# Decay floors, tanh limits, output scale and normalisation on GpSimd; value sums packed in one bank

**Trace summary.** One profiled execution on the slowest core, in us unless ns is written; L12 is line 12 of the kernel. 1 busy time (PEld: TensorE's weight loads), 2 busy tenths in 40 slices (PEclk: granted clock), 3 DMA queues, 4 the chain that ended last, 5 costly groups with the idle time before them and its releaser, 6 DMA issues. The chain is left out here.

```text
span 289.9 us, 5812 instructions
## 1 busy us (share of the span) xinstructions
PE 227.8 (79%) x2085; PEld 125.7 (43%) x2090; DVE 234.0 (81%) x470; ACT 198.5 (68%) x284; POOL 106.6 (37%) x150
## 2 busy tenths in 40 slices
PE   0097357897685775657989999999999999998994
PEld 0063134543444444423443344444444444347993
DVE  4949996988798998999787698989897888536663
ACT  2539135459888989671546697979797978884562
POOL 6981993000041051473344081726354910100000
PEclk9999959999797996795555899999999999999998
DMA  6960000019004000010100101010111110000111
GB/s 205 393 226 1 0 0 2 0 33 381 20 3 147 1 2 0 22 33 0 30 23 25 30 14 45 20 44 17 42 26 42 29 36 3 3 0 2 36 57 54
DMA packets 12594, 14.87 MB, mean 51 GB/s; under 512 B 2312, under 2 KB 10648, under 8 KB 12568
## 3 DMA queue, kind: packets, MB, share of 16 engines
q1 hardware_dynamic: 12568, 14.52, 15.6%
HBM read 10.17 MB, written 1.05 MB: 39 GB/s over the span
## 5 line engine op out<-in xcount | busy, mean ns | idle before, releaser
L1052 DVE TENSOR_REDUCE mx<-ps 128x2 f16<-128x512 f32 x128 | 81.9, 687 | 12.9 <-PE ps L1476 12.2
L1476 PE MATMUL ps<-xpp 32*128 32x256 f16 x256 | 44.5, 300 | 4.4 <-DVE mx L1052 4.1
L456 POOL TENSOR_TENSOR taps<-taps,ropet 128x512 f32<-128x512 f32 x16 | 21.0, 1310 | 50.5 <-ACT taps L632 50.5
L745 ACT ACTIVATE xc<-ps 128x1024 f32<-128x1024 f32 x32 | 30.6, 1003 | 7.3 <-PE ps L1507 7.3
L1507 PE MATMUL ps<-xpp 32*128 32x256 f16 x256 | 27.5, 287 | 0.4 <-ACT xc L745 0.4
L1324 PE MATMUL ps<-W,xq 128*128 128x512 bf16 x91 | 23.1, 396 | 5.6 <-ACT xq L556 1.9
L1476 PEld LDWEIGHTS ps<-xpp 32*128 32x128 f16 x256 | 13.2, 95 | 19.9 <-DVE mx L1052 18.1
L1524 PE MATMUL ps<-xc,dtt 128*32 128x256 f32 x256 | 20.5, 419 | 0.0
L745 ACT ACTIVATE al<-ps 128x1024 f32<-128x1024 f32 x16 | 16.3, 1020 | 3.0 <-PE ps L1507 2.9
L1256 DVE TENSOR_TENSOR uu<-ps,uu 128x1024 fp8e4<-128x1024 f32 x8 | 9.8, 1225 | 9.0 <-ACT uu L810 6.6
L745 ACT ACTIVATE pp<-ps 128x1024 f32<-128x1024 f32 x16 | 16.1, 1010 | 1.1 <-PE ps L1507 1.1
(11 more groups left out here) (174 smaller groups left out, 587.9 us busy)
## 6 DMA issues: line engine op xcount, KB each, us to landing
xpp<-xpp SPq DMA_DIRECT2D x96, 32.0 KB, 1.9
W<-w_x SPq DMA_DIRECT2D x1, 2048.0 KB, 13.0
W<-w_gate SPq DMA_DIRECT2D x1, 2048.0 KB, 7.6
X<-x_in SPq DMA_DIRECT2D x2, 512.0 KB, 4.9
W<-w_dt SPq DMA_DIRECT2D x1, 1024.0 KB, 8.4
W<-w_lin SPq DMA_DIRECT2D x1, 1024.0 KB, 10.3
X<-ctx_in SPq DMA_DIRECT2D x1, 1024.0 KB, 5.4
out<-R SPq DMA_DIRECT2D x8, 128.0 KB, 1.7
```

The costliest lines, as they stand in the source:

```text
L456: pool.tensor_tensor(tqk[:, n], tqk[:, n], ropet[:], ALU.mult).then_inc(qk_add[n], 1)
L745: act.activation(pt[2 * u + q], ps[:, p:p + 2, :], ACT.Exp).then_inc(e_ok, 1)
L1052: dve.tensor_reduce(mx[b][:, hg, :, 2 * pair + e], ps[:, e, :].rearrange("p (q k) -> p q k", q=2), AX, ALU.max, negate=True).then_inc(s_re ...
L1476: yield pe.matmul(ps[:, g % 2, q * D:(q + 1) * D], qst[slot][head, b, hg, q * P:(q + 1) * P], kst[slot][head, b, hg, :], start=True, stop= ...
```

**Timings so far.**

| | before |
|---|---|
| median of three runs | 291.07 us |
| profiled execution | 291.73 us, its span 289.9 us |
| PE busy | 227.8 us, 79% |
| DVE busy | 234.0 us, 81% |
| ACT busy | 198.5 us, 68% |
| POOL busy | 106.6 us, 37% |

**Task.**

```python
# recurrence: B=16, T=64, inner 512
dt = clip(softplus(bitlinear(xc, dt_proj_w)), 0.001, 1.0)
b_t, c_t = clip(bitlinear(xc, x_proj_w), -5, 5)       # two halves
alpha = exp(clip(dt * A, -10.0, 0.0))
prefix = cumprod(alpha); prefix_shift = [1, prefix[:-1]]
hseq = prefix * cumsum(dt * b_t / prefix_shift)
y = silu(nan_to_num(hseq * tanh(c_t)))
x = x + (residual + bitlinear(y, out_proj_w))         # scaled by max|y| of each token
# cross-attention: the 16*64 tokens are seen as 4 x (64 channels x 256); 8 heads of 8 channels
q, k, v = rope(Wq @ layernorm(x)), rope(Wk @ ctx), Wv @ ctx
x = x + Wo @ (softmax(q k^T / sqrt(8)) v) + bo
# feed-forward
x = x + (gelu(n(x) @ Wg0) * (n(x) @ Wg1)) @ Wl        # fp8 operands, n = layernorm
```

**Change tried.** GpSimd takes over from VectorE: the floor of the decays (`floors`), the limits of the tanh (`bounds`), the output scale (`scale_out`), and the normalisation ahead of the queries with its epsilon (`normalise`). GpSimd's program becomes one hand-made order of these, the blanking of the stacks, and the rotations. The value sums of the two head halves hg share 32 rows (the second's weights are read 16 columns earlier and accumulate), so one copy, four transposes, one reciprocal and one product per step take the place of two, eight, two and two. The row of the maxima moves from row 3 to row 31 of each 32, the score matmuls read 31 rows, and the transfer of a zero row into the query stack falls away. Within a step some instructions of TensorE, ScalarE and VectorE change places.

```diff
-            def power(j):
+            def normalise(j):
+                pool.wait_ge(n_ag, j + 1)
+                pool.tensor_scalar(nve[:], nmv[:, 1:2], 1.0, EPS, ALU.mult, ALU.add).then_inc(n_ve, 1)
                 pool.wait_ge(n_ve, j + 1)
                 pool.tensor_tensor(nrs[0][:], nve[:], nhalf[:, 0:1], ALU.pow).then_inc(n_rs, 1)
+                pool.wait_ge(n_rs, j + 1)
+                if j:
+                    pool.wait_ge(qk_full, j)
+                pool.tensor_scalar(x1n, R[:, j], nmv[:, 0:1], nrs[0][:], ALU.subtract, ALU.mult).then_inc(x1n_ok, 1)
+            def floors(g, c):
+                pool.wait_ge(dec_ok, CT * g + 2 * c + 2)
+                a = al[:, g % 2, 2 * c:2 * c + 2].rearrange("p c b t -> p (c b) t")[:, :, 1:TS]
+                pool.tensor_scalar(a, a, DECAY_LO, 0.0, ALU.max, ALU.add).then_inc(al_ok, 1)
+
+            def bounds(g, i):
+                t = GT * (g % 2) + i
+                pool.wait_ge(th_ok, GT * g + i + 1)
+                pool.tensor_scalar(cc[:, t], cc[:, t], TANH_HI, -TANH_HI, ALU.min, ALU.max).then_inc(ccl_ok, 1)
+
+            def scale_out(g):
+                h, ts = g // 2, slice(GT * (g % 2), GT * (g % 2) + GT)
+                pool.wait_ge(mz_ok, g + 1)
+                pool.tensor_scalar(sco[:, h, ts], am[:, h, 2, ts], ws127[:, 3:4], 0.0, ALU.mult, ALU.add).then_inc(so_ok, 1)
...
+            normalise(0)
+            floors(2, 0)
+            floors(2, 1)
+            bounds(2, 0)
+            bounds(2, 1)
+            rotate(1, 0)
+            split(1, 0)
+            normalise(1)
+            floors(3, 0)
+            floors(3, 1)
+            rotate(0, 0)
+            split(0, 0)
+            scale_out(2)
...
-                sp.dma_start(qst[slot][3::32, b], zo[0:GRP, 0, :].rearrange("p (h t) -> p h t", h=HG)).then_inc(
-                    st_in[slot][b], 16)
...
-            def weighted(j, b):
-                act.wait_ge(pv_ok, 4 * j + 2 * b + 2)
+            def weighted(j):
+                act.wait_ge(pv_ok, 4 * j + 4)
...
-                dve.tensor_tensor(att.rearrange("p q (b c) -> p (q b) c", b=2)[:, :, 32 * b:32 * b + 32].rearrange(
-                    "p n (h d) -> p n h d", h=GRP), w[:, :, :, 0:HD],
-                                  rec[:].rearrange("p (n h a) -> p n h a", n=4, a=1).to_broadcast([P, 4, GRP, HD]),
+                dve.tensor_tensor(att.rearrange("p q (n d) -> p (q n) d", d=HD), w[:, :, 0:HD],
+                                  rec[:].rearrange("p (n a) -> p n a", a=1).to_broadcast([P, 32, HD]),
                                   ALU.mult).then_inc(nm_read, 1)
...
-                head = slice(32 * g, 32 * g + 32)
+                head = slice(32 * g, 32 * g + 31)
...
                 for g in range(GRP):
-                    last = pe.matmul(ps[32 * g:32 * g + 32, 6, hg * D:(hg + 1) * D],
-                                     vst[slot][:, k, hg, GRP * b + g, :],
+                    first = 32 * (HEADS * hg + GRP * b + g) - 16 * hg
+                    last = pe.matmul(ps[32 * g:32 * g + 32, 6, b * D:(b + 1) * D],
+                                     vst[slot][:, k].rearrange("p b h d -> p (b h d)")[:, first:first + 32],
                                      pt[2 * u + g // 2][:, g % 2, k * D:(k + 1) * D],
-                                     start=k == 0, stop=k == 1)
+                                     start=hg == 0 and k == 0, stop=hg == 1 and k == 1)
...
-            def divide(j, b):
-                take(nm_read, 2 * j + b + 1)
-                pe.wait_ge(o_read, 2 * j + b + 1)
+            def divide(j):
+                take(nm_read, j + 1)
+                pe.wait_ge(o_read, j + 1)
```

More of the change, by code:

```diff
@@ L147, in decoder @@
               for a in range(2)]
-        zo = stk[1][0:GRP, 4 * HG * D:6 * HG * D].rearrange("p (a t) -> p a t", a=2)
+        zo = stk[1][0:GRP, 4 * HG * D:5 * HG * D].rearrange("p (a t) -> p a t", a=1)
         qst = [part(0, i) for i in range(2)]
@@ L157, in decoder @@
         nrs = [sb(f"nrs{i}", [P, 1]) for i in range(2)]
-        rec = sb("rec", [P, 16])
+        rec = sb("rec", [P, 32])
         spare = lambda a, i: a[:].rearrange("p a c b t -> p (a c b t)")[:, i * 2 * HN:(i + 1) * 2 * HN].rearrange(
@@ L166, in decoder @@
         x1n = xmw[:, 2]
-        oS = [cc[:, 0], cc[:, 1]]
+        oS = cc[:, 0]
         attT = cc[:, 2, 0:D]
@@ L240, in decoder @@
         ccl_ok = sem("ccl_ok")
+        so_ok = sem("so_ok")
         scan_ok = sem("scan_ok")
@@ L323, in _ @@
             sp.dma_start(X[:], ctx_v).then_inc(ctx_in, 16)
-            sp.wait_ge(zo_ok, 6)
+            sp.wait_ge(zo_ok, 5)
             for stack in kst:
-                sp.dma_start(stack[3::32], zo[0:GRP, 1:2, :].to_broadcast([GRP, 2, 512]).rearrange(
+                sp.dma_start(stack[31::32], zo[0:GRP].to_broadcast([GRP, 2, 512]).rearrange(
                     "p b (h t) -> p b h t", h=HG)).then_inc(kone, 16)
@@ L351, in maxima @@
                 sp.wait_ge(mt_read, 2 * j + b + 1)
-                sp.dma_start(qst[slot][3::32, b], mT[b].rearrange("p (h t) -> p h t", h=HG)).then_inc(
+                sp.dma_start(qst[slot][31::32, b], mT[b].rearrange("p (h t) -> p h t", h=HG)).then_inc(
                     m_in[slot][b], 16)
@@ L437, in _, with blank @@
                                    ALU.add).then_inc(w_rounded[i], 1)
-            def power(j):
+            def normalise(j):
+                pool.wait_ge(n_ag, j + 1)
+                pool.tensor_scalar(nve[:], nmv[:, 1:2], 1.0, EPS, ALU.mult, ALU.add).then_inc(n_ve, 1)
                 pool.wait_ge(n_ve, j + 1)
                 pool.tensor_tensor(nrs[0][:], nve[:], nhalf[:, 0:1], ALU.pow).then_inc(n_rs, 1)
-            pool.wait_ge(conv_ok, CT * HALVES)
-            for c, stacks in enumerate((qst, kst)):
-                pool.wait_ge(al_ok, 3 + c)
+                pool.wait_ge(n_rs, j + 1)
+                if j:
+                    pool.wait_ge(qk_full, j)
+                pool.tensor_scalar(x1n, R[:, j], nmv[:, 0:1], nrs[0][:], ALU.subtract, ALU.mult).then_inc(x1n_ok, 1)
+            def blank(c):
+                pool.wait_ge(conv_ok, CT * HALVES)
+                pool.wait_ge(hm_ok, 3 + c)
                 if c == 0:
-                    pool.memset(zo[:, 0], 0.0).then_inc(zo_ok, 1)
-                    pool.memset(zo[:, 1], 1.0).then_inc(zo_ok, 1)
-                for stack in stacks:
+                    pool.memset(zo, 1.0).then_inc(zo_ok, 1)
+                for stack in (qst, kst)[c]:
                     pool.memset(stack, 0.0).then_inc(zo_ok, 1)
-            power(0)
+            def floors(g, c):
[10 more added lines that the diff above has]
+                pool.tensor_scalar(sco[:, h, ts], am[:, h, 2, ts], ws127[:, 3:4], 0.0, ALU.mult, ALU.add).then_inc(so_ok, 1)
             def rotate(n, j):
                 pool.wait_ge(qk_read, 2 * j + 2)
+                pool.wait_ge(in_att, 64)
                 pool.tensor_tensor(tqk[:, n], tqk[:, n], ropet[:], ALU.mult).then_inc(qk_add[n], 1)
@@ L466, in split @@
                     for b in range(2):
-                        pool.wait_ge(st_in[slot][b], 16 * 4 * (j // 2))
+                        pool.wait_ge(st_in[slot][b], 16 * 3 * (j // 2))
                         pool.wait_ge(k_in[slot][b], 16 * 3 * (j // 2))
@@ L471, in split, with pads @@
                 pool.tensor_tensor(qkp[slot][:, 1, n], rot[n], qkp[slot][:, 0, n], ALU.subtract).then_inc(qk_lo[n], 1)
-            pool.wait_ge(in_att, 64)
-            for j in range(NT):
+            def pads():
+                pool.wait_ge(z_ok, CT * HALVES)
+                for i in range(2):
+                    for k in range(2):
+                        pool.memset(vst[i][:, k, :, :, HD + 1:32], 0.0).then_inc(vpad, 1)
+                        pool.memset(vst[i][:, k, :, :, HD:HD + 1], 1.0).then_inc(vpad, 1)
+            floors(0, 0)
+            floors(0, 1)
+            bounds(0, 0)
+            bounds(0, 1)
+            scale_out(0)
+            floors(1, 0)
+            floors(1, 1)
+            blank(0)
+            bounds(1, 0)
+            bounds(1, 1)
+            blank(1)
+            scale_out(1)
+            normalise(0)
[11 more added lines that the diff above has]
+            scale_out(2)
+            bounds(3, 0)
+            bounds(3, 1)
+            rotate(1, 1)
+            split(1, 1)
+            normalise(2)
+            rotate(0, 1)
+            split(0, 1)
+            scale_out(3)
+            pads()
+            rotate(1, 2)
+            split(1, 2)
+            normalise(3)
+            rotate(0, 2)
+            split(0, 2)
+            for j in range(3, NT):
                 rotate(1, j)
@@ L477, in _ @@
                 if j + 1 < NT:
-                    power(j + 1)
+                    normalise(j + 1)
                 rotate(0, j)
                 split(0, j)
[L481 to L486, removed]
             pool.wait_ge(in_f[0], 16)
@@ L745, in exps @@
```

(111 more changed lines are left out.)

**Effect.** Slower: a run takes 3.2% more time than it did.

The changed kernel takes 300.6 us (300.39 to 301.1), the kernel before 291.49 us beside it: a ratio of 1.0318, 95% interval 1.0295 to 1.034. It is 9.1 us slower where 9 us less were forecast. The profiled execution took 300.56 us, its span is 298.8 us against 289.9. Two of the traces further down (floors back on VectorE, normalisation last) come from executions in a slower state, 295.72 and 298.24 us, and are used for order and intervals, the medians for times.

A forecast was written before the change was run, and what follows sets the result against it. VectorE was taken to set the pace up to about 135 us, then TensorE and VectorE together in the attention steps; 291.1 - 5 (front) - 4 (steps) + 0.5 (last division) gave about 282.5 us, range 276 to 288.

The forecast's parts named there:

- some 5 us are won before the attention: Front, up to about 135 us: moved floors, limits, scales and normalisations relieve VectorE by about 10 us; about 5 remain.
- The share of busy time, 8.86 of 30 us: From 90 to 120 us: GpSimd busy 8.86 of 30 us, VectorE 27.80, read as GpSimd being mostly idle.
- 4.7 us of floors: Front: VectorE loses the decay floors, 4.7 us, part of about 10 us of work moved off it.
- my strongest way to the other side: Front: floors queued in GpSimd's ordered list and slowed scans lose the whole gain, first scores late, 293 us; slower 0.06.
- 0.6 us a step, 4 us in all: Attention steps of 13.8 us: packing and normalisation save about 0.6 us a step over seven steps, 4 us.
- The 0.5 us that I added for the larger last division: End of the kernel: the last division is twice as large and gives about 0.5 us back.
- GpSimd's new work would slow VectorE: Front: GpSimd and VectorE slow each other in SBUF, so the new work slows the scans; 3 us lost.
- TensorE's lower clock level: From 135 to 150 us: TensorE busy 13.77 of 15 us at clock 0.50, takes the earlier start only in part, 2 us less.

**Why the prediction was wrong.**

**The main cause.** The decay floors are slow on GpSimd and stand in its list ahead of work on the path. A floor takes 2.05 us there and 0.58 on VectorE; with the floors alone put back on VectorE the kernel takes 291.25 us instead of 300.6, equal to the kernel before. In the traces VectorE's stretch from the first group's largest values to the first row maxima of the attention lasted 55.1 us before, 60.8 us in the changed kernel and 55.2 us with the floors back. That locates 5.7 us of the loss; where the rest arises the traces do not show.

**The step that failed: floors and limits never waited for their input, so an idle GpSimd can make them ahead of the scans, and some 5 us are won before the attention.** For the floors it is wrong, and nothing was won there: the first maxima came 8.6 us later. (The limits were ready in time: no gate waited for one.) That VectorE sat idle 0.0 us ahead of its floors only says that the decays were there when it came, not for how long. In the second group ScalarE's four decays ran from 81.36 to 82.90 us and VectorE's first floor began at 82.58: no lead of the length that GpSimd needs. After the change GpSimd waits 1.56 us for ScalarE there, starts at 85.01 us, and VectorE's scan waits 1.54 us for it. In the third group the decays were done by 105.2 us, but GpSimd's list has a normalisation ahead of the floors and they start at 107.1; that scan waits 2.3 us. The share of busy time, 8.86 of 30 us, said that GpSimd had room, but not that it had room at that moment.

**The price.** I took off VectorE's time (4.7 us of floors) and set no price on the same work on GpSimd. It is 16.3 us for the floors, 9.8 for the normalisations that were 3.4, 7.2 for the limits that were 3.0. An undisturbed floor is 1.92 us (the shortest was 1.915) against 0.42 on VectorE, 4.6 times as long; a normalisation 1.23 against 0.41, three times; a limit 0.61 at its shortest against 0.42, 1.5 times. The Trainium skill, page GPSIMD Engine Reference, section 4.1 Engine selection, sends elementwise work to VectorE, and puts GpSimd at about twice as slow with two inputs and near line rate with one. The trace agrees with the direction, not with the size for these one-input operations: 1.5 to 4.6 times.

**The list in order.** That a floor queued among normalisations and rotations could stall the front was my strongest way to the other side, at 293 us, but I gave slower only 0.06. What I did not see is the reverse, a rotation behind the floors: the first keys left at 133.34 us instead of 119.29, TensorE's first scores waited for them, and the transposes behind those scores held the last gates for 5.95 us. With only the rotation moved ahead of the second normalisation and the last floors the kernel took 296.89 us, 3.7 less; the floors then held the scans longer, 5.8 us in place of 3.9.

**The steps.** I forecast 0.6 us a step, 4 us in all, for the packing and the normalisation together. The packing on its own shortens a step from 13.8 to 13.5 us, and with the normalisation on GpSimd behind the rotations it stays at 13.5: that term was about twice too large. In the whole kernel the packing alone gives 290.87 against 291.23 us, within the measurement's uncertainty. The 0.5 us that I added for the larger last division did not show: from the start of the last row maximum to the end of the span it is 43.0 us in the changed kernel, 43.5 before. I booked the normalisation as relief for VectorE and not as load between GpSimd's two rotations, where it lengthens the way to the keys' transfers from 7.1 to 8.9 us; behind them in one queue stands the row of maxima that TensorE waits for. Steps with a normalisation lasted 14.4 to 14.6 us. With it moved behind both rotations these steps lasted 13.5 us and the kernel took 296.66 us.

**Contention and the clock.** That GpSimd's new work would slow VectorE was right: scans and their products went from 27.8 us (10.7 + 10.9 + 6.2) to 29.3 (11.5 + 10.2 + 7.6), 1.5 us where I had counted 3. TensorE's lower clock level (1.2 GHz, a granted clock of 0.50) came later and for about as long: before, its granted clock was 0.51 on average from 132 to 162 us, until 29 us past the first maxima; after, 0.55 from 135 to 171 us, until 29 us past them, with 0.78 from 153 to 159. Both times it fell when TensorE had little to do (1.36 us of work from 129 to 132 us before, 1.21 from 132 to 135 us after). So neither contention nor this stretch of low clock explains the 9 us. An earlier one may have a share in the late first maxima, which no run tests: from 70 to 80 us the granted clock was 0.63 after and 0.83 before, eight transposes there took 1.97 us instead of 1.09, and VectorE was 2.9 us behind at 80.77 us, ahead of its first wait for a floor. The floors are not needed for that: with the packing alone the clock there was 0.62 and VectorE 2.4 us behind, in a kernel no slower than the one before.

**The whole sum.** The first maxima come 8.6 us later (133.02 to 141.61), and from there to the end it is 157.2 us instead of 156.9: the packing's gain and the normalisation's cost nearly cancel. With floors and normalisation order both undone the kernel takes 288.8 us against 291.63 beside it. So the rest of the change, the packing with it, does pay, by some 2 to 3 us and not the 9 of the forecast; how much of that each part gives is not shown.

**What to carry to other kernels.**

Before work moves to an idle engine, read when its input is ready and when its result is wanted, not only that its present engine never waited: an operation that becomes 4.6 times as long, 1.92 us where its input had been ready for less than half a microsecond, is a new wait. An engine that runs its list in order needs the work that feeds transfers first and the work that can wait last; the same instructions in another order were worth 3.7 and 3.9 us here, by medians of four runs each. Price each moved operation with its own shape on the new engine.

**What the runs showed of the hardware.**

- On GpSimd an operation with two constants on 128x512 float32 took 0.61 us at its shortest when it read 512 elements in a row, and 1.92 us in eight runs of 64; VectorE took 0.42 us for the second. Changing the second operation from addition to minimum left 2.05 us on average. That the runs make the difference is by exclusion. With two values per row instead of two constants, 256 elements in a row took 1.23 us.
- GpSimd and VectorE lengthened each other where they overlapped: GpSimd's rotation product, 1.27 us in the attention steps, took 2.18 us from 114.51 us, and VectorE's masked product at 115.67 us took 1.58 us instead of 0.69. The Trainium skill, page SBUF — State Buffer, section Who interferes with whom, says that a VectorE instruction with two SBUF inputs contends with a GpSimd instruction that reads SBUF; the trace agrees, and both were lengthened.
